# A graph layer whose edge units are ranked by halves of 128 nodes, with 64-row sums and a table in 125-row groups

## The diff under test

The table lies in 5 chunks of 125 partitions x 20 rows, instead of 6 chunks of 128 x 16 and a rest of 106 x 2; a unit has 50 groups of 250 source rows instead of 49 of 256. The edges of a unit are ranked apart for each half of 128 nodes, and each half has 64 rank rows in a group instead of 128 shared ones. So one node one-hot is 128 wide instead of 256, one matmul of a sum contracts over 64 partitions instead of 128, and a rank one-hot is 64 wide. The gathers of the opening wait for each other's landing instead of for the first codes, with a larger number let go ahead. Cut to the core:

```diff
-ROWS = 16
-FIRST_DUOS = 6
-OPEN_DUOS = 14
+TP = 125
+ROWS = 20
+OPEN_DUOS = 24
+PACED_DUOS = 52
-UCH = 4
+TH = 18
+UCH = 2
+HALF = P // 2
...
-        x_chunk = x[0:CHUNKS * CHUNK, :].rearrange("(c p r) d -> c p r d", p=P, r=ROWS)
-        t_chunk = table[0:CHUNKS * CHUNK, :].rearrange("(c p r) d -> c p r d", p=P, r=ROWS)
+        x_chunk = x.rearrange("(c p r) d -> c p r d", p=TP, r=ROWS)
+        t_chunk = table.rearrange("(c p r) d -> c p r d", p=TP, r=ROWS)
...
-                sp.dma_start(xin[:, c * ROWS:(c + 1) * ROWS], x_chunk[c]).then_inc(x_in[c], 16)
-            sp.dma_start(xin[0:RP, CHUNKS * ROWS:CHUNKS * ROWS + RR], x_rest).then_inc(x_in[CHUNKS], 16)
+                sp.dma_start(xin[0:TP, c * ROWS:(c + 1) * ROWS], x_chunk[c]).then_inc(x_in[c], 16)
...
-                sp.dma_start(t_chunk[c] if c < CHUNKS else t_rest, tab[0:p, c * ROWS:c * ROWS + rows]
+                sp.dma_start(t_chunk[c], tab[0:p, c * ROWS:c * ROWS + rows]
                              ).then_inc(table_in[c % 2], 16)
...
+            def wait_for_landing(t):
+                wait_alone(pool, gathered[t // GT % RG], 16 * (t // RING * GT + t % GT + 1), issuing)
             for d in range(DUOS):
-                if d == FIRST_DUOS:
-                    pool.wait_ge(qlT_ready, 1)
-                elif d >= OPEN_DUOS:
+                if 0 < d < PACED_DUOS:
+                    wait_for_landing(DUO * d - 1)
+                if d >= OPEN_DUOS:
                     wait_alone(pool, duo_free, d - OPEN_DUOS + 1, issuing)
                 gather_duo(d)
...
 # place_chunk
-                    mm = nc.tensor.matmul(q_ps, oh_rank[:, c % 2, t],
-                                          oh_pay[:, c * CT + t].rearrange("p k g -> p (k g)"),
+                    for h in range(NT):
+                        mm = nc.tensor.matmul(q_ps[h * HALF:(h + 1) * HALF], oh_rank[:, c % 2, h, t],
+                                              oh_pay[:, h * TH + c * CT + t].rearrange("p k g -> p (k g)"),
...
 # gather_pairs
-                            mm = nc.tensor.matmul(to, wide_l[0:rows, piece % WSLOTS, k, j, :], tab[0:rows, 2 * g + j, :],
+                            mm = nc.tensor.matmul(to, wide_l[0:TP, piece % WSLOTS, k, j, :], tab[0:TP, row_of(g, j), :],
...
 # sum_unit
                             mm = nc.tensor.matmul(unit_ps[h][:, 0:2 * D + 1],
-                                                  wide[:, (NP + p) % WSLOTS, g - lo, h * P:(h + 1) * P],
-                                                  unit_msgs[:, g, 0:2 * D + 1], start=(g == 0), stop=(g == HI - 1))
+                                                  wide[h * HALF:(h + 1) * HALF, (NP + p) % WSLOTS, g - lo, 0:P],
+                                                  unit_msgs[h * HALF:(h + 1) * HALF, g, 0:2 * D + 1],
+                                                  start=(g == 0), stop=(g == HI - 1))
...
 # spread_ranks: one-hots of 64 ranks
-                    nc.vector.tensor_tensor(oh_rank[:, c % 2], iota16[:].unsqueeze(1).to_broadcast([P, CT, P]),
+                    nc.vector.tensor_tensor(oh_rank[:, c % 2],
+                                            iota16[:, 0:HALF].unsqueeze(1).unsqueeze(1).to_broadcast([P, NT, CT, HALF]),
...
 # match_nodes: one instruction for a piece of 6 or 7 groups
-                    for g in range(lo, hi):
-                        ins = nc.vector.tensor_scalar(wide[:, (NP + p) % WSLOTS, g - lo], node16[:], qd[:, g:g + 1], None,
-                                                      ALU.is_equal)
+                    nc.vector.tensor_tensor(wide[:, (NP + p) % WSLOTS, 0:hi - lo, 0:P],
+                                            node16[:, 0:P].unsqueeze(1).to_broadcast([P, hi - lo, P]),
+                                            qd_ps[:, lo:hi].unsqueeze(2).to_broadcast([P, hi - lo, P]), ALU.is_equal
```

More of the change, by code:

```diff
@@ L30 @@
 P = 128
-ROWS = 16
-DVE_ROWS = 4
+TP = 125
+ROWS = 20
+DVE_ROWS = 5
 GT = 8
@@ L46 @@
 PERIOD_STEPS = (2,) * 24
-CATCH_UP = 6
-UT = 36
-UCH = 4
-CT = UT // UCH
+TH = 18
+UT = 2 * TH
+UCH = 2
+CT = TH // UCH
+HALF = P // 2
 PIECE = 6
@@ L55 @@
 PAIRS_BETWEEN = (1, 1, 2, 1, 2, 2, 1, 2, 1, 1, 2, 1, 2, 1, 1, 2)
-ARENA = 29638
+ARENA = 29320
 SCALE = 1024.0
@@ L89, in gnn_program @@
     STEP_DUOS = 2 * GT // DUO
[L90 to L94, removed]
+    CHUNK = TP * ROWS
+    TC = N // CHUNK
     IC = -(-TILES // P)
@@ L102, in gnn_program @@
     MEAN_BUFS = 4
[L103 to L107, removed]
+    HI = N // (2 * TP)
+    HG = HI
+    PAIRS = HI // 2
+    NP = 2 * WSLOTS
+    PIECES = [(p * PIECE + max(0, p - 6), (p + 1) * PIECE + max(0, p - 5)) for p in range(NP)]
     UT0 = PB * BLK * E // (N * P) - 20
     UC = IC * P - UT0
-    assert D == P and ROWS == 2 * GT and UNITS == len(PERIOD_STEPS) and STEPS == EARLY_STEPS + sum(PERIOD_STEPS) and REST <= 2 * P
-    assert REST and REST % 2 == 0 and ODD and CHUNKS >= 3 and HI <= P and NP == 2 * WSLOTS and PIECE % 2 == 0
+    assert D == P and UNITS == len(PERIOD_STEPS) and STEPS == EARLY_STEPS + sum(PERIOD_STEPS)
+    assert TC * CHUNK == N and ODD and TC >= 4 and 2 * HI <= P and PIECES[-1][1] == HI and HI % 2 == 0 and ROWS % 2 == 0
     assert max(hi - lo for lo, hi in PIECES) == WIDEST and PAIRS == 2 + sum(PAIRS_BETWEEN) and len(PAIRS_BETWEEN) == HC * HC
@@ L185, in gnn_program @@
         lead_row = sb("lead_row", [1, SUBS], I32)
-        unit_reach = sb("unit_reach", [1, UNITS], F32)
-        unit_row = sb("unit_row", [1, UNITS], I32)
+        unit_reach = sb("unit_reach", [1, NT * UNITS], F32)
+        unit_row = sb("unit_row", [1, NT * UNITS], I32)
         general_idx = sb("general_idx", [P, 1], I32)
@@ L215, in gnn_program @@
         A_EARLIER = A_COUNT + UT // 2 * HG
-        A_PAY = A_EARLIER + UT * UT
+        A_PAY = A_EARLIER + NT * TH * TH
         A_OHR = A_PAY + 2 * UT * HI
-        A_W = A_OHR + 2 * CT * P
+        A_W = A_OHR + 2 * NT * CT * HALF
         unit_msgs = arena[:, 0:A_LB].rearrange("p (g w) -> p g w", w=RW)
@@ L221, in gnn_program @@
         hits = arena[:, A_LB:A_COUNT].rearrange("p (t g) -> p t g", g=HG)
-        group_count = arena[:, A_COUNT:A_EARLIER].rearrange("p (t g) -> p t g", g=HG)
-        earlier = arena[:, A_EARLIER:A_PAY].rearrange("p (d t) -> p d t", t=UT)
+        hits_by_half = arena[:, A_LB:A_COUNT].rearrange("p (h t g) -> p h t g", h=NT, g=HG)
+        hits_by_count = arena[:, A_LB:A_COUNT].rearrange("p (h s x) -> p h s x", h=NT, s=2)
+        counted = arena[:, A_COUNT:A_EARLIER].rearrange("p (h x) -> p h x", h=NT)
+        group_count = arena[:, A_COUNT:A_EARLIER].rearrange("p (h t g) -> p h t g", h=NT, g=HG)
+        earlier = arena[:, A_EARLIER:A_PAY].rearrange("p (h d t) -> p h d t", h=NT, t=TH)
+        earlier_by_sum = arena[:, A_EARLIER:A_PAY].rearrange("p (h s x) -> p h s x", h=NT, s=2)
         oh_pay = arena[:, A_PAY:A_OHR].rearrange("p (t k g) -> p t k g", k=2, g=HI)
-        group_of = group16[:, UT:2 * UT]
-        group_before = bass.AP(tensor=group_of.tensor, offset=0, ap=[group_of.ap[0], [1, UT], [1, UT]])
-        oh_rank = arena[:, A_OHR:A_W].rearrange("p (b t w) -> p b t w", b=2, t=CT)
+        group_rows = group16[:].rearrange("p (h k t) -> p h k t", h=NT, k=2)
+        group_of = group_rows[:, :, 1]
+        group_before = bass.AP(tensor=group_of.tensor, offset=0, ap=[group_of.ap[0], [2 * TH, NT], [1, TH], [1, TH]])
+        oh_rank = arena[:, A_OHR:A_W].rearrange("p (b h t w) -> p b h t w", b=2, h=NT, t=CT)
         wide = arena[:, A_W:A_W + WSLOTS * WIDEST * BLK].rearrange("p (s g d) -> p s g d", s=WSLOTS, d=BLK)
@@ L230, in gnn_program @@
         assert HI * P <= A_OHR - A_LB and A_EARLIER - A_LB <= 4 * PIECE * P and A_PAY - A_LB <= 6 * PIECE * P
-        assert HG % 2 == 0 and UT % 4 == 0 and HI <= HG
-        hval = arena[:, A_OHR:A_OHR + 4 * ROWS * (D + 2)].bitcast(F32).rearrange("p (s r d) -> p s r d", s=2, r=ROWS)
+        assert HG % 2 == 0 and TH % 2 == 0 and A_W + WSLOTS * WIDEST * BLK <= ARENA
+        hval = arena[:, 4 * ROWS * 13:4 * ROWS * 13 + 4 * ROWS * (D + 2)].bitcast(F32).rearrange("p (s r d) -> p s r d", s=2, r=ROWS)
         SPLIT = 2 * max(FIRST_UC, UC - FIRST_UC)
-        split = [arena[:, k * SPLIT:(k + 1) * SPLIT].bitcast(I32) for k in range(8)]
-        assert 8 * SPLIT <= A_LB and FIRST_UC < UC
+        split = [arena[:, k * SPLIT:(k + 1) * SPLIT].bitcast(I32) for k in range(6)]
+        assert 6 * SPLIT <= A_LB and FIRST_UC < UC
         norm = arena[:, 0:4 * ROWS * 13].bitcast(F32)
@@ L275, in gnn_program @@
         iota_ps = banks[:, 1, 6 * UT + 2 * W:6 * UT + 2 * W + HG]
+        qd_ps = banks[:, 1, 6 * UT + 2 * W + HG:6 * UT + 2 * W + 2 * HG]
+        rank_by_half = rank_ps.rearrange("p (h t) -> p h t", h=NT)
         rel_ps = banks[:, 1, 6 * UT:6 * UT + 2 * W].rearrange("p (b j) -> p b j", b=2)
-        carry_ps = banks[:, 2, 512 - HI:512]
+        carry_ps = banks[:, 2, 512 - NT * HG:512].rearrange("p (h g) -> p h g", h=NT)
         q_ps = banks[:, 7, 0:2 * HI]
@@ L325, in gnn_program @@
```

(105 more changed lines are left out.)

53 lines of the change are left out of this document (20 added, 33 removed).

## The program it belongs to

```python
src, dst = edge_index                      # 200000 edges, sorted by dst; x is 12500 x 128
h   = maximum(layernorm(x), 0)
agg = segment_sum(h[src], dst, 12500)
deg = segment_sum(ones, dst, 12500)
agg = agg / maximum(deg, 1)[:, None]
t = relu(agg @ Wg + h @ Ws + bg)           # 128 -> 128
t = tanh(t @ W1 + b1)                      # 128 -> 512
t = tanh(t @ W2 + b2)                      # 512 -> 512
out = x + (t @ W3 + b3)                    # 512 -> 128
```

## The kernel as it stood

| | before |
|---|---|
| median of three runs | 1442.82 us (1441.53 to 1443.03) |
| profiled execution, its own time | 1441.01 us |
| its span | 1439.1 us |
| TensorE matmuls busy | 1315.1 us (91%) |
| VectorE busy | 1146.5 us (80%) |
| ScalarE / GpSimd busy | 628.9 (44%) / 787.0 us (55%) |
| mean granted TensorE clock | 0.964 |
| gathers (line 598) | 808, 785.2 us busy |
| unit sums (line 765) | 2352 matmuls, 268.0 us |
| unit fetches (line 748) | 2352 matmuls, 327.6 us |
| one-hots of target nodes (line 1461) | 1176, 239.4 us |

### Its profile

How to read it: one execution, slowest core, us unless ns; L and a number is a source line. 1 busy time by engine, 2 the same in 40 slices (tenths; PEclk the granted TensorE clock), 3 DMA queues, 4 the chain that set the end, 5 groups by cost and what they waited for, 6 DMA issues and landing times.

```text
span 1439.1 us, 28115 instructions
## 1 busy us (share of the span) xinstructions
PE 1315.1 (91%) x9736; PEld 1063.9 (74%) x9736; DVE 1146.5 (80%) x2905; ACT 628.9 (44%) x1307; POOL 787.0 (55%) x820
## 2 busy tenths in 40 slices
PE   1117879999999999999999999999999999999998
PEld 1014758888888888878878878878878888888887
DVE  8896658888888888888887987987887887888740
ACT  6704143553553453453453354354354355355243
POOL 0067776656656655555555555655555565565400
PEclk9558989999999999999999999999999999999999
DMA  9332323233233233223323313313313313313300
GB/s 288 160 103 52 109 56 112 54 99 111 54 99 112 58 94 108 75 76 107 92 61 103 107 51 99 110 47 99 110 47 99 108 49 99 108 50 99 99 8 12
DMA packets 75737, 128.98 MB, mean 90 GB/s; under 512 B 18702, under 2 KB 57184, under 8 KB 70992
## 3 DMA queue, kind: packets, MB, share of 16 engines
q1 hardware_dynamic: 49470, 72.56, 15.5%
q0 software_dynamic: 25856, 53.00, 13.9%
q10 hardware_dynamic: 274, 1.60, 0.4%
HBM read 114.00 MB, written 13.10 MB: 88 GB/s over the span
## 4 chain that ended last, share of the span: by engine, by line
PE 87%; DVE 4%; ACT 4%; DMA 3%; issue 2%; POOL 1%; DVEq 0%; SPq 0%; POOLq 0%
PE banks L803 24%; PE banks L748 18%; PE banks L765 17%; PE banks L669 7%; PE banks L817 6%; PE banks L786 6%; PE banks L719 3%; PE banks L775 2%; ACT arena L1000 2%; PE banks L778 1%; DMA xin<-in_x_dram 1%; DMA arena<-unit_codes 1%; POOL ring L598 1%; PE banks L697 1%; PE banks L686 1%
## 5 line engine op out<-in xcount | busy, mean ns | idle before, releaser
L598 POOL DMA_INDIRECT ring<-h_table,idx_all x808 | 785.2, 972 | 569.0 <-issue 199.6
L803 PE MATMUL banks<-dense,w 128*128 128x256 f32 (+1 forms) x1568 | 416.6, 384 | 6.0 <-DMA ring<-h_table,idx_all 5.8
L1085 ACT CAST arena<-banks 128x512 f16<-128x512 f32 x600 | 328.3, 580 | 146.1 <-PE banks L748 140.9
L748 PE MATMUL banks<-xin,arena 128*128 128x256 f16 (+1 forms) x2352 | 327.6, 275 | 20.6 <-DVE arena L1450 18.7
L803 PEld LDWEIGHTS banks<-dense,w 128*128 128x128 f32 x1568 | 264.0, 191 | 41.9 <-ACT dense L1057 9.8
L748 PEld LDWEIGHTS banks<-xin,arena 128*128 128x128 f16 (+1 forms) x2352 | 219.9, 98 | 84.7 <-issue 28.2
L765 PE MATMUL banks<-arena 128*128 128x257 f16 x2352 | 268.0, 273 | 0.0
L765 PEld LDWEIGHTS banks<-arena 128*128 128x128 f16 x2352 | 226.7, 97 | 37.8 <-issue 3.5
L1461 DVE TENSOR_SCALAR arena<-node,qd 128x256 f16<-128x256 f16 x1176 | 239.4, 295 | 1.4 <-PE banks L765 1.2
L1450 DVE TENSOR_SCALAR arena<-arena,code_ptr 128x768 f16<-128x768 f16 (+1 forms) x384 | 155.9, 458 | 57.9 <-DMA arena<-unit_codes 35.1
L669 PE MATMUL banks<-ring,onehot 128*128 (+1 forms) x950 | 177.0, 276 | 5.1 <-issue 4.9
(11 more groups left out here) (126 smaller groups left out, 954.2 us busy)
## 6 DMA issues: line engine op xcount, KB each, us to landing
arena<-unit_codes SPq DMA_DIRECT2D x24, 1568.0 KB, 7.3
ring<-h_table,idx_all POOLq DMA_INDIRECT x808, 2.6
xin<-in_x_dram SPq DMA_DIRECT2D x6, 1024.0 KB, 18.7
h_table<-xin SPq DMA_DIRECT2D x6, 1024.0 KB, 4.2
tblk<-h_table SPq DMA_DIRECT2D x48, 128.0 KB
xblk<-in_x_dram SPq DMA_DIRECT2D x48, 128.0 KB
out_dram<-dense SPq DMA_DIRECT2D x48, 128.0 KB
w<-in_L_gnn_W_dram SPq DMA_DIRECT2D x1, 1024.0 KB, 7.5
```

The source lines that it names most:

```text
L598: nc.gpsimd.indirect_dma_start(out=ring_tiles[:, t % RING, 0:2 * D], out_offset=None, in_=table, in_offset=bass.IndirectOffsetOnAxis(ap=id ...
L748: mm = nc.tensor.matmul(to, wide_l[0:rows, piece % WSLOTS, k, j, :], tab[0:rows, 2 * g + j, :], start=(j == 0), stop=(j == 1))
L803: mm = nc.tensor.matmul(l3_ps[c][:, 0:w], w2[:, q, c * P:(c + 1) * P], h2T[:, q, 0:w], start=(q == 0), stop=(q == HC - 1))
L1085: nc.scalar.copy(unit_msgs[:, 2 * pr:2 * pr + wide_of, 0:2 * D], unit_ps[pr % 2][:, 0:wide_of * 2 * D].rearrange("p (g d) -> p g d", d=2 * ...
```

## Forecast, written ahead of the run

TensorE was taken to pace the steady periods, only just, and paced gathers to delay the opening. 1442.8 us plus 80 lost in the opening less 20 gained in the periods gave about 1503 us, range 1450 to 1550.

## On the chip

The kernel now needs 12.4% more time.

The changed kernel took 1619.11 us (median of 9 runs, 1612.64 to 1634.59) where the kernel before took 1442.28 us in the same comparison (10 runs). The ratio is 1.1236, with a 95% interval from 1.1201 to 1.1270: 177 us slower. The profiled execution took 1625.21 us, its span 1623.4 us against 1439.1.

A forecast was written before the change was run, and what follows sets the result against it.

The forecast's parts named there:

- Two terms of the sum: Whole kernel: 80 us lost in the opening and 20 us gained in the periods, set against 1442.8 us.
- Transfers of 125 partitions use five of the sixteen engines: Opening: if engines must divide partitions evenly, five move some 115 GB/s; 6.4 MB in and out take about 110 us.
- Two paced gathers take about 3.8 us: Opening: landing 2.58 us after issue, next gather 1.25 us later; a pair takes 3.8 us in place of 2.5.
- 60 to 100 us lost in the opening: Opening: later table and paced gathers together cost 60 to 100 us, entered in the sum as 80.
- Two 64-row sums run side by side: Steady periods, TensorE: paired sums take about 5.6 us out of the 11.2 us of a unit.
- The codes come no sooner: Steady periods: codes' arrival stays, so only about 1.4 us, VectorE's remaining wait for sums, reaches the next fetch.
- narrower rank matmuls bring 0.8 us more: Steady periods, ahead of the codes: narrower rank matmuls may give 0.8 us; a 50th group and wider carry sums take 0.4 back.
- 15 to 30 us gained in the periods after all: Steady periods: 1 to 1.8 us in each of 23, 25 to 40 us in all, entered as 15 to 30.
- what could eat the gain: Steady periods: TensorE idling lowers its clock, seen falling to 0.78 within one slice; that could eat the gain.

## Looking back

### Why the prediction was wrong

The direction was right and the size was not: 1503 us was forecast, outside of whose range (1450 to 1550) the measured 1619.1 lies. The main cause of the slowdown is the pacing of the gathers in the opening, each pair waiting for the landing of the one before: taking out the pacing alone brought the kernel from 1619.1 to 1509.5 us. The second cause is the transfers of 125 partitions, 33 us: with these alone cut into 112 and 13 partitions it took 1585.7 us. With both taken back it took 1468.9 us (so the cut gave 40.6 us once the pacing was gone), and the rest above the kernel before (1440.9 us, timed beside these runs) is TensorE's clock: with matmuls put into its idle time as well, it took 1432.3 us.

Two terms of the sum failed. The opening was to lose 80 us and lost 154.5, chiefly because a pair of gathers was priced at 3.8 us and took 4.85; the periods were to gain 20 us and lost 31.5, because the clock had no price. Together that is 126 us; the profiled execution, 1625 us, lay 122 us above the forecast.

- **Transfers of 125 partitions use five of the sixteen engines, some 115 GB/s, so the gathers begin at 100 to 120 us**: right. The share was 0.32 (5/16), 133 to 135 GB/s, and the gathers began at 117.8 us. The Trainium skill ("DMA: Bandwidth & Descriptors", under "Why a DMA increments its semaphore by 16 and not by 1") says that a transfer uses the largest number of engines up to 16 that divides the outermost dimension on both sides. The traces agree: 106 partitions gave a share of 0.13 (two engines), 125 gave 0.32, and cut into 112 and 13 the share was 1.02.
- **Two paced gathers take about 3.8 us, the 52 pairs nearly 200 us, and the second step of the first full period waits until about 300 us**: the mechanism was right, and this is the term that was mis-sized. The sum was 1.25 us between two issues and 2.58 us to a landing. It left out the hand-over from the landing back to GpSimd: 0.80 us from there to the next gather. A round took 4.58 us, with some slower ones 4.85 us on the mean of the 51 rounds from 119.3 to 366.6 us. Against 3.8 us that is some 52 us more, and the step waited until 370.0 us instead of the 218 us of before.
- **60 to 100 us lost in the opening**: the late table and the slow rounds were seen, but the loss was set lower than their sum: gathers that begin at 100 to 120 us and need 200 us keep the step waiting until 300 to 320, which is 82 to 102 us after 218, and 80 were counted. The two do add up nearly in full (the third time that a unit's codes are stored came 118 us sooner without the pacing, 40 us sooner with the transfers cut, 153 us with both): the gathers are one chain from the table's last byte to the first full period, and TensorE waited 137 us for them.
- **Two 64-row sums run side by side and take about 5.6 us out of a unit's 11.2**: right. 59 ns each against 113; the stretch of the sums fell from 11.87 to 7.34 us. The Trainium skill ("TensorEngine Tiling (Array Packing)", under "Key Properties") says that tiles of the array work independently and that a change of tiling mode drains the engine. The first agrees with these 59 ns. The second agrees with idle time of the weight loads where matmuls of 128 rows and columns and those of 64 follow each other: the weights behind the 64-row sums came 0.21 us late, and those of the rank matmuls 0.33 us, where before neither had such a gap, and the next matmul started some 0.09 us later than before. No run takes the drain apart from other costs of the change of shape. The weight loads behind the sums, after and before:

```profile
831.91 1.59 PEld L792 LDWEIGHTS banks<-dense,w 128*128 128x128 f32 x8 [0.21 <-issue]
```

```profile
723.45 1.60 PEld L786 LDWEIGHTS banks<-dense,w 128*128 128x128 f32 x8
```

- **The codes come no sooner, so only about 1.4 us of this reaches the next fetch, and narrower rank matmuls bring 0.8 us more**: the limit was right, the gain was not. The fetch came 13.88 us after the store of the codes, and 13.65 before, so it came later. Two things were wrong in the 1.4 us. It took the codes' travel as fixed: from the issue of the codes' load to the first one-hots made of them it took 8.49 us instead of 7.62. Why they travelled longer was not tested; the codes themselves grew by 2% only (50 groups instead of 49). And it was the longest such wait of the 21 periods before, taken for the usual one: VectorE waited 16 times for the sums, 0.72 us a period on the mean. Of the 0.8 us of the rank matmuls, 0.27 us was seen at full clock. The waits for the sums before, 240 to 1380 us (total, times, longest):

```profile
DVE counts L1477 <- PE banks L765: 15.1, 16, 1.4
```

- **15 to 30 us gained in the periods after all**: wrong, and wrong in sign: 31.5 us lost in 21 periods. The prediction named the clock as what could eat the gain and gave it no price of its own; it only set 25 to 40 us down to 15 to 30. TensorE idled 3.4 to 5.8 us before each fetch, in 19 of 21 periods the granted clock fell to 1.2 GHz, and the stretch from the fetch to the next store of codes took 40.62 us on the mean instead of the 39.08 us it takes at 2.4 GHz. That is 1.54 us a period, about the whole of the 1.50 by which the period grew. With matmuls that compute nothing put into the idle time, the clock stayed up in 19 of 21 periods and the kernel went from 1468.9 to 1432.3 us.

### What to carry to other kernels

Before a wait is put into a loop of transfers, count the round that it makes: issue, landing, and the hand-over back to the issuing engine; here it was 4.58 us where the free stream took 2.5, on a stretch that TensorE had to wait out. Look at the number of partitions of every large transfer: 125 rows a chunk tidied up the layout and left eleven of sixteen engines idle. Read a wait that a forecast rests on over all periods, and not from one. And work taken from an engine that shares its pace with a round trip turns into idling, which can cost more than it saved; where the idling stays, filling matmuls kept the clock up in most periods and gave 36.7 us.

### What the runs showed of the hardware that was not expected

- An idle stretch of TensorE of only 3.4 to 5.8 us in a period of 54 us was enough to lower its clock for a while: after it the clock stood at 0.50 for 3.41 or 6.83 us in 19 periods and not at all in 2, of which one had idled 3.73 us. Periods that idled as little as 3.40 us fell, too, and with the filling matmuls two periods that idled 2.16 and 2.17 us fell where one of 2.52 us did not; the length of the idling alone does not tell which.
- GpSimd went on 0.80 us after a landing, and TensorE 0.88 us (369.12 to 370.01).
- The rank matmuls of 64 columns each, two side by side, took 0.60 us for 18 instead of 0.97, though they stream 100 columns instead of 98.
- With the loads of x cut into 112 and 13 partitions all engines were busy from 20 to 30 us (share 1.02), and yet the core moved 219 GB/s, where with loads of 128 partitions it had moved 359 (share 0.99). The cause is open.
- 28 matmuls of 256 columns that compute nothing took 3.22 us in each period and made the kernel 36.7 us faster.
